# Next chunk's seeds computed over a recurrent step loop, o gate with stationary weights, and zero matmuls in every step

## The edit

The next chunk's seeds are multiplied during the steps of the current chunk: f after step 2, i after 3, g after 4, o after 6, one after the other in one bank that the product with y shares. ScalarE copies f and i to SBUF, VectorE turns g and o, and ScalarE copies all four into the gates' banks at the chunk's end, in place of TensorE's writes. The o gate's weights become stationary, 64 columns each, so the step has no transpose of o; VectorE turns wy, g's seeds and o's seeds in three of the eight steps at that place. TensorE multiplies zeros (bf16) ahead of rec: 256 columns in steps 0, 2, 3, 4 and 6, twice 512 in steps 1, 5 and 7. At the start the LSTM weights are loaded ahead of the others, ScalarE halves the recurrent weights of three gates and VectorE those of the fourth, and zeros are multiplied between the first steps too. The loops of VectorE and ScalarE are unrolled, to 6 and 4 chunks.

```diff
+EARLY = 1
+G_COLS, O_COLS = 32, 64
+WARM_UPS, WARM_SEEDS, WARM_COLS = 9, 4, 512
+SEED_F, SEED_I, SEED_G, SEED_O, PRODUCT_Y = 2, 3, 4, 6, 0
+DVE_CHUNKS, ACT_CHUNKS = 6, 4
...
+        def product_unit(ps, right, w, gate, width, cols):
             for m in range(HALVES):
                 for k in range(HALVES):
-                    for at in range(0, 128, G_COLS):
-                        lo = G + 128 * m + at
-                        last = nc.tensor.matmul(g_ps[at:at + G_COLS, m, cols], w[:, k, lo:lo + G_COLS], right(k),
+                    for at in range(0, 128, width):
+                        lo = gate + 128 * m + at
+                        last = nc.tensor.matmul(ps[at:at + width, m, cols], w[:, k, lo:lo + width], right(k),
                                                 start=False, stop=k == HALVES - 1, skip_group_check=True)
             return last
...
+        def pe_next_seeds(pe, s, t0, first=False):
+            def multiply(gate, signal):
+                def columns(a, j):
+                    if gate in (F, I):
+                        return a[:, gate + HB * j:gate + HB * (j + 1)]
+                    return a[:, gate:gate + HID].rearrange("p (k n) -> p k n", k=HALVES)[:, :, C * j:C * (j + 1)]
+                ones, row = (ones_first, bias_row) if first else (ones_bf, bias_bf)
+                for j in range(GROUPS):
+                    nc.tensor.matmul(seed_ps[C * j:C * j + ROWS, 0:HB], ones[:, :], columns(row, j),
+                                     start=True, stop=False, skip_group_check=True)
+                for k in range(HALVES):
+                    for j in range(GROUPS):
+                        last = nc.tensor.matmul(seed_ps[C * j:C * j + ROWS, 0:HB], x_seed[:, k, :],
+                                                columns(wx_sb[:, k], j), start=False, stop=k == HALVES - 1,
+                                                skip_group_check=True)
+                last.then_inc(signal, STEPS)
+            if s == SEED_F:
+                pe.wait_ge(x_in, 2 * t0 + 32)
+                if not first:
+                    pe.wait_ge(wy_ready, t0)
+                multiply(F, f_multiplied)
+            if s == SEED_I:
+                pe.wait_ge(f_kept, t0 + STEPS)
+                multiply(I, i_multiplied)
+            if s == SEED_G:
+                pe.wait_ge(i_kept, t0 + STEPS)
+                multiply(G, g_multiplied)
+            if s == SEED_O:
+                pe.wait_ge(g_turned, t0 + STEPS)
+                multiply(O, seeded)
+        def pe_zeros(n, cols=WARM_COLS):
+            for i in range(n):
+                nc.tensor.matmul(rec_ps[0:C, 0:cols], idle_bf[:, 0:C], idle_bf[:, 0:cols], start=True, stop=True,
+                                 skip_group_check=True)
+        def pe_step_zeros(s):
+            if s in (SEED_F, SEED_I, SEED_G, SEED_O, PRODUCT_Y):
+                pe_zeros(1, WARM_COLS // 2)
+            else:
+                pe_zeros(2)
+        def pe_y(pe, t0):
+            pe.wait_ge(y_ready, t0)
+            pe.wait_ge(o_turned, t0)
+            product(seed_ps, ROWS, lambda k: y_new[:, k, :], wt_sb, True).then_inc(wy_summed, STEPS)
+        def pe_rec(pe, s, vv, zeros=True):
             pe.wait_ge(s_ready, vv + 1 + EARLY)
+            if zeros:
...
+                pe_step_zeros(s)
             product(rec_ps, BATCH, lambda k: spikes[:, k, (s - 2) % STEPS, :], v_sb, True).then_inc(rec_summed, 1)
...
-            if spiking:
-                pe_rec(pe, s, t - LAG)
-            if lstm and more and s == STEPS - 1:
-                pe_seed(pe, t0 + STEPS, t + 1)
...
+        def pe_lstm(pe, t0, s, halved=False):
+            t, at = t0 + s, BATCH * s
+            pe.wait_ge(h_ready, t + 1)
+            for ps, gate, summed, was_set, n in ((f_ps, F, f_summed, f_set, 1), (i_ps, I, i_summed, i_set, 2)):
+                if halved:
+                    pe.wait_ge(fig_halved, n)
+                elif s == 0:
+                    pe.wait_ge(was_set, t0)
+                product(ps, ROWS, lambda k: h_left(s, k, at), wh_sb, False, gate).then_inc(summed, 1)
+                if halved:
+                    pe_zeros(1)
+            for ps, gate, width, summed, was_set in ((g_ps, G, G_COLS, g_summed, g_set),
+                                                     (o_ps, O, O_COLS, o_summed, o_set)):
+                if halved and gate == G:
+                    pe.wait_ge(fig_halved, 3)
+                elif halved:
+                    pe.wait_ge(o_halved, 1)
+                elif s == 0:
+                    pe.wait_ge(was_set, t0)
+                product_unit(ps, lambda k: h_of(s)[:, k, :], wh_sb, gate, width,
+                             slice(at, at + BATCH)).then_inc(summed, 1)
...
+            if spiking and s == PRODUCT_Y + 1:
+                dve_wy(dve, t0)
+            if s == SEED_G + 1:
+                dve_turn(dve, g_next, g_multiplied, g_turned, t0 + STEPS)
+            if s == SEED_O + 1:
+                dve_turn(dve, o_next, seeded, o_turned, t0 + 2 * STEPS)
             dve.wait_ge(o_ready, t + 1)
-            nc.vector.transpose(ot[:, :], o_rows).then_inc(h_parts, 1)
-            if spiking and s == 0:
-                dve.wait_ge(y_ready, t)
-            dve.wait_ge(h_parts, 2 * (t + 1))
...
+                for step, multiplied, kept_in, kept in ((SEED_F, f_multiplied, f_next, f_kept),
+                                                        (SEED_I, i_multiplied, i_next, i_kept)):
+                    if s == step + 1:
+                        act.wait_ge(multiplied, t0 + STEPS)
+                        nc.scalar.activation(kept_in[:, :], seed_ps[:, 0:HB], ACT.Copy).then_inc(kept, STEPS)
...
-                nc.scalar.activation(o_rows, o_ps[:, 0:HB], ACT.Tanh, scale=0.5).then_inc(o_ready, 1)
+                nc.scalar.activation(by_half(to[:, :]), o_ps[:, :, BATCH * s:BATCH * (s + 1)], ACT.Tanh,
+                                     scale=0.5).then_inc(o_ready, 1)
                 act.wait_ge(c_ready, t + 1)
-                nc.scalar.activation(c_tanh, scan[:, :, 2], ACT.Tanh, scale=0.5).then_inc(h_parts, 1)
-        def pool_drive(pool, slot, vv):
+                nc.scalar.activation(c_tanh, scan[:, :, 2], ACT.Tanh, scale=0.5).then_inc(tanh_ready, 1)
+            act.wait_ge(f_kept, t0 + STEPS)
+            nc.scalar.activation(f_ps[:, 0:HB], f_next[:, :], ACT.Copy).then_inc(f_set, STEPS)
+            act.wait_ge(i_kept, t0 + STEPS)
+            nc.scalar.activation(i_ps[:, 0:HB], i_next[:, :], ACT.Copy).then_inc(i_set, STEPS)
+            act.wait_ge(g_turned, t0 + STEPS)
+            nc.scalar.activation(g_ps, g_next[:, :, 0:ROWS], ACT.Copy).then_inc(g_set, STEPS)
+            act.wait_ge(o_turned, t0 + STEPS)
+            act.wait_ge(o_ready, t0 + STEPS)
+            nc.scalar.activation(o_ps, o_next[:, :, 0:ROWS], ACT.Copy).then_inc(o_set, STEPS)
...
+            sp.wait_ge(first_in, 16)
+            sp.wait_ge(wh_in, 16)
+            sp.dma_start(a_row[:, :], alpha_row.to_broadcast([128, HID])).then_inc(weights_in, 16)
+            for dst, src in ((v_sb, v), (noteye_sb, noteye), (wt_sb, wt), (eye_sb, eye)):
+                load_matrix(dst, src, weights_in)
...
+            act.wait_ge(wh_in, 16)
+            for gate in (F, I, G):
+                nc.scalar.activation(wh_sb[:, :, gate:gate + HID], wh_sb[:, :, gate:gate + HID], ACT.Copy,
+                                     scale=0.5).then_inc(fig_halved, 1)
...
-            with chunk_loop(mybir.EngineType.DVE, 2 * STEPS) as t0:
-                dve_chunk(dve, True, True, True, t0)
+            with chunk_loop(mybir.EngineType.DVE, 2 * STEPS, DVE_CHUNKS) as t0:
+                for n in range(DVE_CHUNKS):
+                    dve_chunk(dve, True, True, True, t0 + STEPS * n)
...
+            pe_zeros(WARM_SEEDS)
+            for s in range(STEPS):
+                pe_lstm(pe, 0, s, s == 0)
+                pe_step_zeros(s)
+                pe_next_seeds(pe, s, 0, True)
...
             with chunk_loop(mybir.EngineType.PE, STEPS) as t0:
-                pe_chunk(pe, True, True, True, t0 - STEPS, end)
-                pe_chunk(pe, True, True, True, t0, body)
-            pe_chunk(pe, True, True, False, LAST, end)
-            pe_chunk(pe, False, True, False, TIME, range(STEPS))
-            pe_rec(pe, STEPS, TIME - 1)
+                for s in range(STEPS):
+                    pe_lstm(pe, t0, s)
+                    pe_rec(pe, s, t0 + s - LAG)
+                    if s == PRODUCT_Y:
+                        pe_y(pe, t0)
+                    pe_next_seeds(pe, s, t0)
```

More of the change, by code:

```diff
@@ L17 @@
 GATES = 4
-F, I, O, G = (g * HID for g in range(GATES))
-ORDER = [1, 0, 2, 3]
+F, I, G, O = (g * HID for g in range(GATES))
+ORDER = [1, 0, 3, 2]
 ZW = GATES * HID
@@ L48, in sb, with chunk_loop @@
             return ctx.enter_context(nc.sbuf_tensor(name, shape, dtype))
-        def chunk_loop(engine, first):
-            return nc.Fori(first, TIME, STEPS, engines=(engine,), hint_back_edge=True)
```

(180 more changed lines are left out.)

25 lines of the change are left out of this document (3 added, 22 removed).

## The computation

```python
# layer 0, an LSTM: h0 = cond, c0 = 0
xW = einsum('ntd,dg->ntg', x, Wx) + b
a = xW_t + prev_h @ Wh
i, f, o = (sigmoid(a[:, n*256:(n+1)*256]) for n in (0, 1, 2))
g = tanh(a[:, 768:])
next_c = f * prev_c + i * g
next_h = o * tanh(next_c)
x = x + hs
# layer 1, spiking: u0 = s0 = cond, Vz is V without its diagonal
ut = a * (ut - st) + (1 - a) * (wx_t + st @ Vz)
st = (ut - 1.0 > 0)
x = x + s
```

## Where the time went without the edit

| what | value |
|---|---|
| median of 3 runs | 2121.39 us (2118.37 to 2121.84) |
| the profiled execution, its span | 2120.12 us, 2118.3 us |
| busy share PE, DVE, ACT, POOL | 76%, 84%, 35%, 26% |
| chain that ended last, by engine | DVE 70%, ACT 15%, issue 12%, PE 2% |
| granted TensorE clock 0-20, 20-40, 40-60, 60-80 us | 0.84, 0.56, 0.69, 0.97 |
| granted clock 1000 to 1016.2 us | 1.00 |

### One profiled run, no edit

One profiled execution on the slowest core, in us unless ns is written; L12 is line 12 of the kernel. 1 busy time (PEld: TensorE's weight loads), 2 busy tenths in 40 slices (PEclk: granted clock), 3 DMA queues, 4 the chain that ended last, 5 costly groups with the idle time before them and its releaser, 6 DMA issues.

```text
span 2118.3 us, 258504 instructions
## 1 busy us (share of the span) xinstructions
PE 1608.3 (76%) x113228; PEld 1430.8 (68%) x113228; DVE 1774.0 (84%) x10524; ACT 744.5 (35%) x5122; POOL 559.4 (26%) x2575
## 2 busy tenths in 40 slices
PE   6777777777777777777777777777777777777776
PEld 5666666666666666666666666666666666666665
DVE  5888888888888888888888888888888888888886
ACT  2333333333333333333333333333333333333332
POOL 2222222222222222222222222222222222222222
PEclk7999999999999999999999999999999999999998
DMA  2000000000000000000000000000000000000000
GB/s 74 3 3 3 3 3 3 4 3 3 3 3 3 3 3 3 3 3 4 3 3 3 3 3 3 3 3 3 3 4 3 3 3 3 3 3 3 3 3 4
DMA packets 56722, 10.25 MB, mean 5 GB/s; under 512 B 55712, under 2 KB 55840, under 8 KB 56448
## 3 DMA queue, kind: packets, MB, share of 16 engines
q1 hardware_dynamic: 56160, 9.46, 2.4%
q10 hardware_dynamic: 544, 0.53, 0.1%
HBM read 7.87 MB, written 2.10 MB: 5 GB/s over the span
## 4 chain that ended last, share of the span: by engine, by line
DVE 70%; ACT 15%; issue 12%; PE 2%; DVEq 1%; DMA 0%; ACTq 0%; POOLq 0%; POOL 0%
DVE ft_ps L259 13%; DVE ot L272 10%; DVE rec L242 10%; DVE ft_ps L266 9%; DVE u L248 8%; ACT scan_add L339 6%; DVE c_half L284 5%; ACT tf L336 5%; DVE unit_ps L259 4%; DVE h_pad L278 3%; DVE spikes L251 3%; ACT scan_mul L342 3%; DVE scan_add L262 2%; DVE wy L237 1%; ACT ft_ps L347 1%
## 5 line engine op out<-in xcount | busy, mean ns | idle before, releaser
L172 PE MATMUL f_ps<-wh_sb,h_pad 128*16 128x64 f32 x16384 | 430.2, 223 | 492.0 <-DVE h_pad L278 488.6
L172 PEld LDWEIGHTS f_ps<-wh_sb,h_pad 128*16 128x16 f32 x16384 | 251.0, 96 | 660.1 <-DVE h_pad L278 656.4
L336 ACT ACTIVATE tf<-ft_ps 128x4 f32<-128x4 f32 x1024 | 178.2, 174 | 1224.8 <-DVE ft_ps L259 1224.8
L351 POOL TENSOR_TENSOR decay<-u,a_unit 128x4 f32<-128x4 f32 x1024 | 205.5, 201 | 1254.6 <-DVE u L248 1239.6
L182 PE MATMUL g_ps<-h_pad,wh_sb 128*32 128x2 f32 x32768 | 465.8, 173 | 1.1 <-issue 1.1
L172 PE MATMUL o_ps<-wh_sb,h_pad 128*16 128x64 f32 x16384 | 457.8, 222 | 0.9 <-issue 0.9
L172 PE MATMUL rec_ps<-v_sb,spikes 128*2 128x64 f32 x16416 | 451.3, 220 | 6.4 <-DVE spikes L251 6.4
L182 PEld LDWEIGHTS g_ps<-h_pad,wh_sb 128*32 128x32 f32 x32768 | 431.8, 112 | 3.6 <-issue 3.6
L172 PE MATMUL i_ps<-wh_sb,h_pad 128*16 128x64 f32 x16384 | 420.5, 220 | 2.2 <-issue 2.2
L259 DVE STREAM_TRANSPOSE ft_ps<-f_ps 128x64 f32<-128x64 f32 x1024 | 271.8, 265 | 48.7 <-PE f_ps L172 48.0
L172 PEld LDWEIGHTS rec_ps<-v_sb,spikes 128*2 128x2 f32 x16416 | 299.6, 85 | 8.7 <-DVE spikes L251 8.7
(11 more groups left out here) (79 smaller groups left out, 1737.8 us busy)
## 6 DMA issues: line engine op xcount, KB each, us to landing
x_seed<-x SPq DMA_DIRECT2D x128, 16.0 KB, 1.6
x_res<-x SPq DMA_DIRECT2D x128, 16.0 KB, 1.6
out<-out_unit SPq DMA_DIRECT2D x128, 16.0 KB, 1.4
wx_sb<-wx SPq DMA_DIRECT2D x1, 1024.0 KB, 6.5
wh_sb<-wh SPq DMA_DIRECT2D x1, 1024.0 KB, 8.6
bias_sb<-bias ACTq DMA_DIRECT2D x1, 384.0 KB, 4.2
wt_sb<-wt SPq DMA_DIRECT2D x1, 256.0 KB, 8.7
v_sb<-v SPq DMA_DIRECT2D x1, 256.0 KB, 9.3
```

The lines of the kernel that those rows point to most:

```text
L172: last = nc.tensor.matmul(ps[C * j:C * j + rows, 0:HB], left(k), w[:, k, lo:lo + HB], start=start and k == 0, stop=k == HALVES - 1, skip_g ...
L336: nc.scalar.activation(by_half(tf[:, :]), batch_rows(ft_ps), ACT.Tanh, scale=0.5).then_inc(forget_parts, 1)
L351: nc.gpsimd.tensor_tensor(decay[:, :], u[:, :], a_unit[:, :], ALU.mult).then_inc(decay_ready, 1)
```

## On the chip

The kernel now needs 68.7% more time.

The changed kernel takes 3576.81 us (median of 4 runs, 3575.98 to 3577.98) against 2121.41 us: a ratio of 1.6866, 95% interval 1.6837 to 1.6895. It is 1455 us slower.

A forecast was written before the change was run, and what follows sets the result against it. Bound by one serial loop from h to h through TensorE, VectorE and ScalarE, with TensorE partly free. Gains of 47, 13, 26 and about 10 us sum to 96 us (about 2025 us); 15 us allowed for waits gives 2040 us, range 2005 to 2085.

The forecast's parts named there:

- if the zeros hold the clock: At the start, until 60 us: halving of weights and low clock cost over ten microseconds; about 10 us would go.
- its way to a slower kernel: TensorE's free time filled, f or rec 0.1 us late every step: 102 us back, about 2125 us; chance of slower 0.08.
- o's transpose: In five steps of eight, removing it lets h start about 0.04 us earlier: gain 26 us.
- The boundary: At each chunk's boundary, seeds no longer hold TensorE ahead of the f product: 0.37 us each, gain 47 us.
- the step behind it: Step after the boundary, 0.10 us too long: wy's transpose moves to the place of o's; gain 13 us.

## Review

### Why the prediction was wrong

The forecast was 2040 us, from shorter steps at an unchanged clock. Measured were 3576.81 us against 2121.41 us.

**The main cause is o's product with stationary weights: it leaves TensorE at 1.2 GHz.** With o's product alone put back (h stationary, o's weights moving, the transpose kept) and all the rest of the change in place, the kernel took 2097.50 us at a granted clock of 0.992; the changed kernel runs at 0.502. In the other direction, o's product alone changed in the kernel before raised it to 2961.92 us at a clock of 0.643.

**The step that failed** is that all durations in the loop were taken at the full clock of the trace before; the loss of the clock was put at nothing, without a reason. The prediction spoke of the clock only for the start ("if the zeros hold the clock"), and its way to a slower kernel, in which the zeros, o's loads and the seeds fill TensorE's free time, priced 0.1 us a step (102 us, 2125 us in all). What happened is that the products in the loop take nearly twice as long or more (from one start to the next f 0.42 us instead of 0.24 us, g 0.72 us instead of 0.28 us), so that TensorE, 2% of the chain before, is 99% of it. The change takes away o's 16 matmuls of 64 moving columns a step and puts in 16 of 2 columns, with weight loads going on for 0.94 of their 0.95 us. The kernel before has one product of that form, g, beside four with 64 moving columns, and its clock is 0.987; no row showed that it would stay with two of that form, and the forecast should have given its loss a chance and a price of its own.

**Busy is not enough.** TensorE is busy for 100% of the span, and its clock stays at 0.50. The Trainium skill, page "TensorE: Matmul & The Clock Gate", section "What's actually happening", says that a monitor sets the clock by how busy TensorE has been; with busy time as the profile counts it, the trace disagrees. By that rule the changed kernel would have kept the full clock.

**Zeros did not do it.** Without them in the loop the kernel took 3224.63 us at 0.503, so at the lower clock they only cost 352 us. Spread over the whole array they took 161 us more, at the same clock. A burst of 40 ahead of the loop raised the clock to 1.00, and in the third step of the loop it was back at 0.50; so a start that loses the clock is not the cause either.

**The sum of the loss.** One way through the runs: 841 us from o's weights in the kernel before (2961.92 - 2121); 263 us more in the changed kernel without its zeros (3224.63 - 2961.92); 352 us for the zeros (3576.81 - 3224.63). Together 1455 us. No run isolates what makes up the 263 us; the step times of the two traces give an estimate. The kernel before with o's weights stationary ran about 370 of its 1024 steps at the higher clock, 0.9 us shorter each; the other had one such step, at the start: some 330 us more. Against that the other's boundary steps take 3.01 us on average instead of 4.45 us, some 180 us less, and four steps a chunk take 3.20 us instead of 2.99 us, some 110 us more; together about 260 us. In the kernel before with o's weights stationary the clock came back behind many boundaries, where the seeds are multiplied in one piece; the changed kernel spreads them, and its clock never came back. That the spreading is the reason is an argument, not a test.

**o's transpose (taking it out of the step was expected to gain 26 us).** Wrong in sign, the clock aside. At the full clock o's product takes 0.56 us with stationary weights (1020.34 to 1020.90 us in the kernel before with that alone changed) instead of the 0.23 us from its start to that of rec before (1011.28 to 1011.51 us). The tanh of o waits for it and starts only at 1021.02 us, behind the end of the scan (1020.97 us), the tanh of c stands behind that, and the step is 2.08 us instead of 1.95 us: by estimate 0.13 x 1024 = 133 us lost at the full clock. That the product of o would still be off the path was taken for granted and not priced.

**The boundary (a gain of 47 us was expected) and the step behind it (13 us).** Right in mechanism, and the first right in size. Freed of the seeds, the boundary's step was to gain 0.37 us, with 0.1 us left to loop edges and the second write of h. With o's product put back it took 1.95 us instead of 2.42 us at most boundaries and 2.59 us at every sixth, where VectorE's loop of six chunks starts anew: 2.06 us on average, a gain of 0.36 us. The step behind it took 1.99 us instead of 2.05 us in most chunks, a gain of 0.06 us where 0.10 us was expected. The net gain of that kernel is only 24 us: a transpose of g's seeds beside o's makes one step of a chunk 2.08 us long, and once in six chunks this step and two others take about 0.2 us more.

**Open.** Whether loads of 64 columns or the form with two moving columns loses the clock: the run with 32-column loads had the low clock too (0.502), but TensorE also stood still for 919 us there ahead of o, waiting for issue.

### What to carry to other kernels

Before weights are made stationary for a product with few moving columns, look at what that product did for TensorE's clock: a product off the path can be what keeps the engine at full speed. Read the granted clock of every run first; a chain that turns from another engine to TensorE at half the clock is one cause, not many. Filler matmuls are work like any other: where they failed to hold the clock they only cost time, here 352 us.

### What the runs showed of the hardware

- A TensorE that is busy for 100% of 3574.2 us can be granted half its clock throughout (0.502), and one that waits for h for 489 us in all, 0.48 us a step, can be granted nearly all of it (0.987 in the kernel before).
- 16 fp32 weight loads of 64 columns, each with a matmul of two moving columns, take 0.56 us at the full clock and 0.95 us at the lower; the same product in 16 matmuls of 64 moving columns took 0.23 us at the full clock.
- With 16 more loads and matmuls in each step of TensorE's loop, the instruction queue moved 18.86 MB instead of 0.25 MB, and TensorE waited 919 us for issue ahead of o's matmuls.
